# Moving weight pieces, routing steps, mixed tiles and one PSUM bank in a fused tokenizer, attention and mixture-of-experts kernel

## The diff under test

The fourth unit's product gets PSUM bank 7, the bank of the logits, and the units after it turn through banks 4 to 6 from there. VectorE reads the first logits before the second pair's maxima. One weight load of ScalarE is issued behind its copies of the output weights and of the first output. On VectorE one normalized row comes before the first low part. Pieces are split after other units. The count of the routing runs after unit 70 in place of 73, with the steps behind it moved; six copies into the slot records go from VectorE to GpSimd. Mixed tiles are tiles 16 to 23 in place of 12 to 19. The loads of the last expert start at routed tile 2 and their splitting at tile 5, in place of 0 and 3.

```diff
-MIXED0 = 12
+MIXED0 = 16
-NINE_FROM = 3
+NINE_LOAD, NINE_FROM = 2, 5
...
-        LIGHT = (72, 75, 77, 79)
+        EARLY_PIECES = dict.fromkeys((44, 47, 49, 51, 54, 55, 56, 58, 61, 63, 67, 68, 69, 70, 77, 79, 85, 86, 87, 88, 89, 90), 1)
+        EARLY_PIECES.update({81: 2, 82: 2, 83: 3, 84: 3})
...
-            if n < 89:
-                count_here = int(n in (86, 87, 88)) if u in UP_UNITS else 2 if u >= MCH else int(n not in LIGHT)
-                LATE_COUNT[n] = min(count_here, LATE_PIECES.index((8, 0)) - PIECES - sum(LATE_COUNT))
+            if n < 91:
+                LATE_COUNT[n] = EARLY_PIECES.get(n, 0)
             elif n < 94:
-                LATE_COUNT[n] = int(n in (90, 91, 93))
+                LATE_COUNT[n] = int(n > 90)
...
         def bank_of(n):
-            return (n - LATE_FROM) % 7 if LATE_FROM <= n < LATE_TO else 4 + n % 3
+            if n <= FOURTH:
+                return 4 + n
+            return (n - LATE_FROM) % 7 if LATE_FROM <= n < LATE_TO else 4 + (n - FOURTH - 1) % 3
...
+                if n == FOURTH:
+                    pe.wait_ge(lg_read, 1)
...
+            if k == 1:
+                pe.wait_ge(ff_mul, UP_UNITS.index(FOURTH) + 1)
...
-            ffn_tensor(pe, 62, 74)
+            ffn_tensor(pe, 62, 71)
             count(pe)
-            ffn_tensor(pe, 74, B * SH_UNITS)
+            ffn_tensor(pe, 71, B * SH_UNITS)
...
             norm_row(dve, 1)
+            norm_row(dve, 2)
             first_low(dve, 0)
-            norm_row(dve, 2)
...
+            read_logits(dve, 0)
             max_vector(dve, 1)
             bound_scales(dve)
-            read_logits(dve, 0)
...
-            ffn_split_vector(dve, 68, 70)
+            ffn_split_vector(dve, 68, 69)
             route_experts_2()
-            ffn_split_vector(dve, 70, 74)
+            ffn_split_vector(dve, 69, 71)
             route_counts()
+            ffn_split_vector(dve, 71, 74)
+            route_slots()
             ffn_split_vector(dve, 74, 76)
-            route_slots()
-            ffn_split_vector(dve, 76, 79)
             route_table()
-            ffn_split_vector(dve, 79, 88)
+            ffn_split_vector(dve, 76, 88)
...
+            pool.wait_ge(ro_v.sem, ro_v.at("lsub"))
+            for k in range(2):
+                for word in (1, 3 * k):
+                    pool.tensor_copy(PAY[:, k * NT:(k + 1) * NT, word].bitcast(U32), lc("token")).then_inc(pay, 1)
+            pool.wait_ge(ro_v.sem, ro_v.at("sel"))
+            for k, m in enumerate((M0, M1)):
+                pool.tensor_copy(PAY[:, k * NT:(k + 1) * NT, 2], m).then_inc(pay, 1)
...
-                    pool.wait_ge(ro_v.sem, ro_v.at("w1"))
+                    pool.wait_ge(ro_v.sem, ro_v.at("idx"))
+                    pool.wait_ge(pay, 6)
...
-            splits(act, 7, 8)
+            split(act, 7)
             act.wait_ge(cm_p.sem, cm_p.at("wo"))
             act.wait_ge(s_padz, 64)
             act.activation(WO, PS[:, 7, :], ACT.Copy).then_inc(cm_a.now("wo"), 1)
             out_scalar(act, 0)
+            loads_after(act, 7)
...
-            if c < PIECES:
-                act.dma_start(big[:, SHARED0 + c * PIECE:SHARED0 + (c + 1) * PIECE], a["weights"][E - 1][:, c * PIECE:(c + 1) * PIECE]).then_inc(
-                    s_nine[c % 4], 16)
+            k = c - NINE_LOAD
+            if 0 <= k < PIECES:
+                act.dma_start(big[:, SHARED0 + k * PIECE:SHARED0 + (k + 1) * PIECE], a["weights"][E - 1][:, k * PIECE:(k + 1) * PIECE]).then_inc(
+                    s_nine[k % 4], 16)
```

More of the change, by code:

```diff
@@ L1309, in passes @@
             return pe.matmul(out, a_low, b_high, start=False, stop=stop)
-        LATE_FROM, LATE_TO = 46, 106
+        LATE_FROM, LATE_TO, FOURTH = 46, 106, 3
         BANKS = [bank_of(n) for n in range(B * SH_UNITS)]
@@ L1953, in rows_high, with loads_after @@
                 row_high(act, t)
+        def loads_after(act, q):
+            for later in (q + 1, q + 2, q + 3):
+                if later in AHEAD and later - ahead(later) == q:
+                    load_piece(act, later)
         def splits(act, q0, q1):
@@ L1958, in splits @@
                 split(act, q)
-                for later in (q + 1, q + 2, q + 3):
-                    if later in AHEAD and later - ahead(later) == q:
-                        load_piece(act, later)
+                loads_after(act, q)
         def ffn_splits(act, n0, n1):
@@ L2161, in build @@
             + ["p0", "r0", "p1", "r1", "fl", "sa", "sb", "fl2", "sab", "sc", "fl3", "sabc", "sl", "sl2", "t", "t2", "t3", "spare0", "spare1", "i56", "idx"]
-            + ["tok0", "tok1", "own0", "own1", "w0", "w1",
+            + [
                "cmp", "exp", "cmp2", "expr", "exps", "expw", "expx", "expc", "same", "landed", "exp2", "exp7", "block", "block7", "eoff"])
         ro_a = steps("ro_a", ["exp"])
+        pay = sem("pay")
         ro_p = steps("ro_p", ["count"])
@@ L2343, in route_table @@
             nc.vector.scalar_tensor_tensor(IDX, SLT, 1.0 - P * SLOT_TILES, SL, ALU.mult, ALU.add).then_inc(did("idx"), 1)
[L2344 to L2350, removed]
         def route_offsets():
```

## What the kernel has to compute

```python
h = tok(x, ...)                                   # state-space kernel, 8 x 256 x 512
h = concatenate([h, txt], axis=1)                 # 8 x 384 x 512
h = h + attn(layernorm(h), ...)                   # causal, one head, 64 wide
# feed-forward, on y = layernorm(h)
scores = softmax(y @ gate_weight.T)               # 8 experts in 4 groups
topk_w, topk_i = group_limited_topk(scores)       # best 2 groups, then best 2 experts
e = (silu(y @ gate_w.T) * (y @ up_w.T)) @ down_w.T      # each routed expert, 352 wide
shared = (silu(y @ sh_gate.T) * (y @ sh_up.T)) @ sh_down.T   # 704 wide
h = h + routed_sum(e, topk_w, topk_i) + shared
```

## Baseline

| what | value |
|---|---|
| time, median of 3 | 801.4 us |
| profiled execution, its time / its span | 802.05 us / 800.2 us |
| TensorE busy | 721.1 us, 90% of the span |
| VectorE, ScalarE, GpSimd busy | 490.8, 307.6, 333.6 us |
| granted TensorE clock, mean | 0.99 |
| TensorE busy, 60 to 200 us | 124.25 of 140 us |
| TensorE busy, 200 to 460 us | 255.02 of 260 us |
| TensorE busy, 460 to 560 us | 93.39 of 100 us |
| TensorE busy, 560 to 760 us | 200 of 200 us |

### One profiled run, no edit

One profiled execution on the slowest core, in us unless ns is written; L12 is line 12 of the kernel. 1 busy time (PEld: TensorE's weight loads), 2 busy tenths in 40 slices (PEclk: granted clock), 3 DMA queues, 4 the chain that ended last, 5 costly groups with the idle time before them and its releaser, 6 DMA issues.

```text
span 800.2 us, 17952 instructions
## 1 busy us (share of the span) xinstructions
PE 721.1 (90%) x6446; PEld 448.8 (56%) x6447; DVE 490.8 (61%) x965; ACT 307.6 (38%) x602; POOL 333.6 (42%) x299
## 2 busy tenths in 40 slices
PE   0088898989999999999899989989999999999995
PEld 0088796754454555565454535655665666656562
DVE  7999559869674748667765524645444444444443
ACT  6967444352351533453233503332233232333321
POOL 2279754110660221300077733333455646555422
PEclk9999999999999999999999999999999999999999
DMA  7265471240822152957253558978789999887844
GB/s 294 53 182 122 99 295 42 67 111 21 207 57 71 61 141 77 228 157 177 44 163 87 152 127 171 147 146 139 128 141 175 156 156 168 153 132 133 136 61 53
DMA packets 122136, 104.74 MB, mean 131 GB/s; under 512 B 89760, under 2 KB 89888, under 8 KB 121424
## 3 DMA queue, kind: packets, MB, share of 16 engines
q1 hardware_dynamic: 93792, 45.48, 25.0%
q0 software_dynamic: 15744, 34.40, 24.4%
q10 hardware_dynamic: 12528, 23.86, 10.8%
HBM read 47.78 MB, written 29.56 MB: 97 GB/s over the span
## 4 chain that ended last, share of the span: by engine, by line
PE 65%; DVE 13%; POOL 9%; issue 5%; DMA 4%; ACT 3%; ACTq 0%; DVEq 0%; POOLq 0%
PE PS L2450 10%; PE PS L2451 10%; PE PS L2452 10%; POOL slots_dram L1924 6%; PE PS L1307 6%; PE PS L1309 6%; PE PS L1308 6%; PE PS L758 3%; DMA work<-big 3%; PE PS L2488 2%; PE PS L2458 2%; PE PS L2462 2%; PE PS L2460 2%; POOL big L538 1%; PE PS L927 1%
## 5 line engine op out<-in xcount | busy, mean ns | idle before, releaser
L2450 PE MATMUL PS<-big,work 128*128 x396 | 134.2, 339 | 8.0 <-DMA work<-big 5.7
L2451 PE MATMUL PS<-big,work 128*128 x396 | 134.0, 339 | 0.0
L2452 PE MATMUL PS<-big,work 128*128 x396 | 134.0, 338 | 0.0
L2533 ACT ACTIVATE work<-PS 128x768 f16<-128x768 f16 x52 | 42.1, 810 | 158.4 <-PE PS L2488 154.9
L2582 DVE SCALAR_TENSOR_TENSOR work<-work 128x352 f16<-128x352 f32 x52 | 30.4, 584 | 89.8 <-ACT work L2540 89.8
L1924 POOL DMA_INDIRECT slots_dram<-work x48 | 49.8, 1038 | 80.6 <-DVE work L2350 66.3
L1307 PE MATMUL PS<-work,big 128*128 128x384 f16 (+1 forms) x236 | 62.7, 288 | 2.1 <-ACT work L1389 2.1
L2666 POOL DMA_INDIRECT out_dram<-work x20 | 31.4, 1572 | 75.3 <-DVE work L2627 37.1
L1308 PE MATMUL PS<-work,big 128*128 128x384 f16 (+1 forms) x236 | 62.8, 287 | 0.0
L1309 PE MATMUL PS<-work,big 128*128 128x384 f16 (+1 forms) x236 | 62.4, 288 | 0.0
L1397 ACT ACTIVATE work<-work 128x384 f16<-128x384 f32 (+1 forms) x48 | 25.0, 522 | 95.7 <-DVE work L1412 93.4
(11 more groups left out here) (348 smaller groups left out, 1751.2 us busy)
## 6 DMA issues: line engine op xcount, KB each, us to landing
big<-in_weights ACTq DMA_DIRECT2D x33, 272.0 KB, 3.2
work<-in_weights ACTq DMA_DIRECT2D x31, 272.0 KB, 2.9
x_dram<-big SPq DMA_DIRECT2D x24, 256.0 KB, 3.4
out_dram<-big SPq DMA_DIRECT2D x24, 256.0 KB, 3.1
work<-in_shared ACTq DMA_DIRECT2D x20, 256.0 KB, 4.5
work<-big POOLq DMA_DIRECT2D x5, 512.0 KB, 6.0
big<-big SPq DMA_DIRECT2D x4, 384.0 KB, 4.7
big<-in_shared SPq DMA_DIRECT2D x1, 1280.0 KB, 13.0
```

The costliest lines, as they stand in the source:

```text
L2450: pe.matmul(out, x_high, w_high, start=start, stop=False)
L2451: pe.matmul(out, x_high, w_low, start=False, stop=False)
L2452: return pe.matmul(out, x_low, w_high, start=False, stop=stop)
L2533: act.activation(AT[c % 2], PS[:, TBK, :].bitcast(F16)[:, 0:2 * len(FCH) * P], ACT.Copy).then_inc(m.acopy, 1)
```

## Timing with the edit

Change in run time: -1.3%.

The changed kernel takes 790.2 us (median of 6 runs, 787.93 to 794.45), the kernel before beside it 801.53 us (6 runs, 799.17 to 806.33). The ratio is 0.9869 with a 95% interval of 0.9833 to 0.9904: faster by 11.3 us, in the interval by 7.7 to 13.4 us. The profiled execution of after took 789.99 us, its span is 788.2 us, 12.0 us less than before.

The account below looks back on a forecast made before the run. The prediction took TensorE to bound the kernel wherever the change acts, so only its few idle gaps could be won. Its terms, 2.5 + 2.8 + 1.7 = 7.0 us, gave 794.4 us, range 789.5 to 799.3 us.

Parts of the forecast that it names:

- The mixed tiles' place: In the routed stage, placing mixed tiles four tiles later costs TensorE nothing by itself.
- last expert's loads: Routed stage: loading two tiles later thins the DMA crowd behind a 12.25 us transpose, winning 1.7 of 2.9 us.
- The start of the routed stage: Before the first routed transpose: count about 6 us earlier, six copies off the path, wait vanishes; 2.8 us, mean of two.
- early part: Attention of the first two pairs: TensorE's 1.8 and 2.1 us waits for ScalarE go, 2.5 of 3.9 us won.
- The later wait of 2.0 us: Placed after the early attention waits: TensorE's wait for a low part from nearly full VectorE, 2.0 us, may grow.
- The strongest way to a slower time: Tiles 5 to 12: later loads meet gathers and output additions, two transposes stretch 8 us each; about 805 us, slower 0.07.

Follow-up runs that it names:

- the early part alone: The kernel before with only the fourth unit's bank, the earlier first logits read, one later load and one earlier normalized row changed: 797.58 us, ratio 0.9977.

## Afterwards

### Why the prediction was right in its direction and wrong in two causes

**The main cause.** The gain is the earlier slot table. Slot writes start at 390.46 us in place of 398.67 us, and what they feed, the table, the first gather and the first transpose, now ends when TensorE's units end (469.2 and 469.1 us), where TensorE waited 3.40 us before. Two runs show it. The routing and the pieces moved alone in the kernel before took 790.13 us, against 790.2 us for the whole change. The changed kernel with nothing but the start of the slot writes held to about 398 us took 799.53 us, ratio 0.999 [0.996, 1.002] to the kernel before; its trace has a wait of 6.63 us before routed tile 0. So what else the change wins ahead of the routed stage counts only as the table comes early too.

**Where the path runs.** The prediction held that TensorE bounds the kernel and that only its idle gaps can be won. The first held: from tile 9 to the end the two traces differ by 0.1 us. The second did not: some 4.9 of the 12.0 us between the two traces are TensorE's busy time for the same products, at a higher granted clock. The mixed tiles' place, a forecast of no cost by itself, was moved in the runs only together with the last expert's loads, and no cost of the two is resolved (ratio 0.9979 [0.9937, 1.0022]).

**The start of the routed stage, forecast 2.8 us: right mechanism, too small.** The wait at tile 0 went as forecast and was the 3.40 us one of the two. The slot writes came 8.2 us earlier, where the forecast had about 6 us (three units of 12 products, at 105 products in 20 us, are 6.9 us) and the copies. The term left out the clock behind the wait. In the kernel before the granted clock was 0.66 between 475 and 480 us, with products 0.29 us apart in place of 0.15, the lower of its two levels (1.2 in place of 2.4 GHz); after it is 1.00. By the start of tile 7's SiLU that is another 1.4 us. The Trainium skill (TensorE: Matmul & The Clock Gate, "What's actually happening") says that a gate on TensorE's clock has a half-rate state and follows how busy the engine has been. The traces agree in the half rate: 0.29 against 0.15 us.

**The last expert's loads, forecast 1.7 us: the gain came, the cause was wrong.** The step that failed is that loading the last expert two tiles later thins the crowd of transfers at tile 8. The wait there (2.27 us, 4.1 us with the lower clock) did go. But the changed kernel with the loads and their splits put back to tiles 0 and 3 took 790.55 us with no wait near tile 8, and with the later loads in place but the slot writes held, a 2.0 us wait stood at tile 9. So with an early table the loads' place is worth nothing that the runs resolve; what it is worth with a late one is open. Nor does the table's start alone decide on this wait. With the loads at their old places it stood in the traces of two kernels with the routing moved (slot writes from 391.9 and 394.1 us) and was missing in one with only the early part moved (from 395.9 us); with only the mixed tiles and the loads moved it was missing, too (from 399.1 us). It is partly chance: with the routing and pieces moved alone, the profiled execution had it (795.39 us), and the other four runs took only 789.46 to 790.77 us. Which transfers meet in such an execution was not isolated, and the cause of this wait stays open.

**The early part, forecast 2.5 us of 3.9: no waiting time was won in the traces.** The two waits for ScalarE went, and the step that failed is that waits for VectorE would take back only 1.4 us of them. They took nearly all: 2.4, 1.7 and 1.3 us of waits where the kernel before had 1.1, 1.1 and none, with smaller ones besides. From 103 us to the third pair TensorE is idle 9.30 us before and 9.29 us after. The stretch is 1.4 us shorter after, all of it busy time at a higher clock. In eight traces its length is 113.8 to 114.7 us with the early part and 114.2 to 115.4 us without it, so even these 1.4 us are not shown to be the change's. Alone, this part took 797.58 us, ratio 0.9977 [0.9938, 1.0015], which doesn't resolve so little.

**The later wait of 2.0 us, forecast as one that may grow: wrongly placed.** The total over all waits doesn't say when a wait happened. It stood at 399.5 us, behind the routing's last steps and the six copies on VectorE. It was still there with the early part alone and gone in both kernels in which the routing was moved without the early part, one with the weight pieces and one without; a new wait of 0.5 us for transposed rows is taken off. That is the 1.5 us which no term of the sum had.

**The sum.** 7.0 us were forecast, 11.3 us measured. The two traces give 1.4 (early, busy time and no wait) + 1.5 (the misplaced wait) + 3.2 + 1.4 (tile 0 and its clock) + 4.1 us (tile 8 and its clock) = 11.6 us; 0.35 us ahead of the change make up most of the 12.0 us. The measured 790.2 us lie 0.7 us inside the range: that the range held owes something to a term that won nothing, one that was won for another reason, and one that was missing. The strongest way to a slower time, later loads that meet later gathers and stretch two transposes beyond the queued tiles, didn't occur in the changed kernel: one wait for transposes of 0.2 us is left.

### What to carry to other kernels

Where one stage ends on an engine that is full and the next begins with a serial chain on another (here 64 us of slot writes, a read back, a gather, a transpose), the distance between the two ends is what an earlier start can win; test it by holding the chain's start back by one wait and reading what comes back. Once the ends meet, more earliness should win nothing (no run here tested that), and another releaser shows up, here a weight piece's low part for 2.59 us. Before a wait enters a sum, look up when it happened, and count a slower clock behind it as a chance and not as a certainty. A shorter stretch is split into idle and busy time before it is put down to a wait.

### What the runs showed of the hardware that was not expected

- A wait of 2.27 us before tile 8 of the kernel before was followed by granted clock 0.75 between 525 and 530 us and cost 1.86 us more, nearly doubling its price. Such a price is not paid each time. Of ten waits of 1.86 us or more from the routing's end on, in the traces of six kernels, five were followed by the half rate (6.63, 3.40, 2.51, 2.27 and 2.02 us) and five were not (2.40, 2.02, 2.01, 2.01 and 1.86 us). The 2.0 us wait at the routing's end is in both lists: half rate behind it with the early part alone, full rate in the kernel before. After the 3.40 us wait the first products still came at full rate, 0.15 us apart, and the half rate began only with the fifth; after the 6.63 us wait it was half from the first.
- Slot writes of GpSimd, 48 in a row, took 64.1 us in the kernel before, 0.95 to 1.5 us busy each with 0.30 us between them, and 65.2 us in the changed one. Their row ends ahead of their data: the last ended at 462.81 us, and the read back was released 1.42 us later by "DMA slots_dram". The Trainium skill (Perfetto Trace Analysis, "DMA Instruction — SWDGE (GPSIMD)") says that such a row ends when the descriptors are made and not when the data has moved; the 1.42 us agree.
- The same prologue, ahead of everything the change touches, reached the first transposes of the tokenizer's output (line 769) at 100.98 to 103.73 us in the profiled executions of eight kernels. A single profile's span is therefore compared by its stretches, not by its end.
